# The queries' weights issued three places earlier in the load order of an attention and expert kernel

## The chip, the cores and the metric

The kernel runs as one program on the 8 cores of one Trainium2 chip. Each core computes 256 of the 2048 tokens of the output, and no core waits for another. The metric is device time in microseconds of the slowest core. Before the change three runs gave 268.5, 268.42 and 268.2, with a median of 268.42.

## The reference

The layer normalises 2048 tokens of width 128, then computes two branches from the normalised tokens and joins them:

```python
xn = _layernorm(x)
s = attention(xn)          # 16 heads of 64, scores + relative position bias, softmax, @ Wo
g = _silu(ffn(xn))         # 8 experts, two of them chosen per token, 128 -> 512 -> 128
x = x + s * g
```

In the attention, `q = xn @ Wq`, `k = xn @ Wk` and `v = xn @ Wv` are 128 by 1024 products, the bias depends only on the distance of the two tokens (32 buckets, saturated beyond 90), and the softmax runs over all 2048 keys. In the expert branch `h = relu(xf @ W1[e] + b1[e])` and `y = h @ W2[e] + b2[e]`, weighted by the gates of the two largest router logits.

## The kernel before

The heads are taken in 8 pairs. For each pair 8 steps run over the keys, 256 keys in a step: scores on TensorE, the near bias on VectorE, exp and the rounded high part on ScalarE, the low part on GpSimd, and the product with the tokens on TensorE. Products are split into a high and a low part, so most of them are three matmuls. That steady stage begins some 60 us into the span. What lies ahead of it is the setup: statistics and normalisation of all tokens, transposes of tokens and weights, queries and first keys, the bias by distance, and the eight experts.

Each engine runs its own instructions in the order of a table written by hand (`TENSOR_ORDER`, `SCALAR_ORDER`, `VECTOR_ORDER`, `POOL_ORDER`), and SyncE (SP) issues nearly all loads in the order of `LOAD_ORDER`. An engine that waits at one job holds up every job that stands behind it in its table. The jobs that matter here:

- `x_own.0`, `diffs.0`, `ident.0`: the core's own 256 tokens, the one-hot rows of the bias, the identity. They are issued first.
- `w1.e`: the first layer of expert e, 256 KB, rows of 2 KB (issued on L338). ScalarE rounds it (`w.0`, L855), VectorE takes the low part (`w_low.0`, L1061), and TensorE's `up.0` multiplies it.
- `x.0`, `x.1`: the two halves of all tokens, 512 KB each in rows of 512 bytes (L358). VectorE's `stats.0` (L996, L999) waits for the first half; then come ScalarE's square root (L806), VectorE's `scale.0` and the normalisation `norm.0` (L881 on ScalarE) and `norm.1` (on GpSimd), and TensorE's transposes of the tokens.
- `q.0`: the queries' weights, 512 KB in rows of 4 KB (L388, destination `PR`). TensorE's `a.0` (L532) transposes them and ScalarE saves the result (`a.0`, L820, destination `PH`).
- `store.0` (L364): SP writes the bias by distance to memory. It waits until ScalarE has saved both halves of it (`u.0` and `u.1`, L810), and the loads of the keys', values' and output weights stand behind it on SP.

VectorE's table begins `own.0 xq.0 w_low.0 stats.0 scale.0 stats.1`, ScalarE's begins `own.0 w.0 u.0 xq.0 stats.0 a.0 u.1 norm.0`. So the rounding of the first expert stands ahead of the statistics of the tokens on both engines, and the save of the queries' weights stands behind the square root of the statistics on ScalarE.

The waits that the loads release:

```python
act.wait_ge(w1_in[e % WR], 16 * (e // WR + 1))   # ScalarE, high_w, for w1.e
dve.wait_ge(rest_in[i], 16)                      # VectorE, stats, for x.i
pe.wait_ge(q_in, 16)                             # TensorE, turn_weights, i == 0, for q.0
```

Of the kernel before, what the change touches and what calls it, by code (L numbers as in the profile page):

```python
# [69 lines left out]
def jobs(text):  # L70

    return [(job.split(".")[0], int(job.split(".")[1])) for job in text.split()]
# [28 lines left out]
SCALAR_LOADS = jobs(  # L101
    "emb.0")
LOAD_ORDER = jobs(
    "x_own.0 diffs.0 ident.0 w1.0 x.0 q.0 x.1 far.0 b1.0 router_bias.0 router.0 w1.1 w2.0 w1.2 store.0 k.0 w2.1 "
    "w2.2 v.0 w1.3 o.0 tables.0 w2.3 w1.4 tables.1 w1.5 w2.4 w1.6 w2.5 w2.6 w1.7 w2.7 tables.2 row.0 b2.0")

TENSOR_STEPS = [jobs(step) for step in (
# [1268 lines left out]
```

## Time and profile before

| what | value |
|---|---|
| median of three runs | 268.42 us |
| the profiled execution | 269.08 us |
| its span on the slowest core (core 0) | 267.5 us |
| spans of the eight cores | 264.9 to 267.5 us |
| TensorE busy | 251.2 us, 94% of the span |
| VectorE, ScalarE, GpSimd busy | 73%, 72%, 65% |
| granted TensorE clock of core 0 | 0.995 |
| read from memory | 12.38 MB |

The span runs from the first to the last instruction of a core; the profiled execution's time is 1.58 us above the span of its slowest core. TensorE's share is an average over the whole program. The page's 40 slices show it at 9 tenths nearly everywhere after the first 15 us, while in the opening slices the DMA engines are busier than any compute engine.

### The profile page before, as it was taken

What the parts mean: (1) busy time and instruction counts of PE and PEld (TensorE: products, weight loads), DVE (VectorE), ACT (ScalarE), POOL (GpSimd) and SP (SyncE); (2) the same over time, 40 slices, a digit from 0 to 9 for tenths busy, and PEclk for the clock granted to TensorE, in tenths of its full rate; (3) what the DMA queues carried; (4) which work ended last, traced back from release to release, by engine and by line L of the source; (5) the groups of instructions that cost most, each with busy time, mean ns of one, the idle gap of its engine ahead of it and who ended that gap; (6) DMA issues with size and microseconds to landing.
All of it is one profiled execution on the core that took longest, in us unless ns stands there. A gap on an engine that the chain in (4) does not pass through costs nothing.

```text
span 267.5 us, 6247 instructions; the slowest of 8 cores (264.9 to 267.5 us)
## 1 busy us (share of the span) xinstructions
PE 251.2 (94%) x2422; PEld 205.2 (77%) x2422; DVE 191.9 (72%) x345; ACT 195.6 (73%) x270; POOL 173.2 (65%) x160
## 2 busy tenths in 40 slices
PE   3799799999899999999999999999999999989991
PEld 0187699998678888878887887788788888878881
DVE  3398976995991788389877987784778389818654
ACT  2259774846877787877977787977897877979850
POOL 2067500314698877987799789788978997791301
PEclk9999999999999999999999999999999999999997
DMA  6878934420020003000300030031000000000000
GB/s 106 228 186 265 230 99 120 117 89 1 1 82 9 1 2 86 3 1 2 89 0 2 10 80 0 2 74 16 0 2 2 2 2 0 2 0 4 4 0 20
DMA packets 17549, 13.00 MB, mean 49 GB/s; under 512 B 10040, under 2 KB 14912, under 8 KB 17520
## 3 DMA queue, kind: packets, MB, share of 16 engines
q1 hardware_dynamic: 15024, 12.53, 18.5%
q10 hardware_dynamic: 2496, 0.08, 0.6%
q8 instruction: 19, 0.31, 0.5%
q14 instruction: 10, 0.08, 0.1%
HBM read 12.38 MB, written 0.20 MB: 47 GB/s over the span
## 4 chain that ended last, share of the span: by engine, by line
PE 65%; DVE 9%; ACT 8%; DMA 7%; issue 6%; SPq 2%; ACTq 1%; POOL 1%; DVEq 0%
PE CT L690 21%; PE ST L658 8%; PE DB L658 6%; PE DB L741 6%; PE CT L609 4%; PE DB L690 4%; DMA xe<-in_x 4%; DMA PR<-in_wo 4%; DVE mx L1179 3%; ACT PR L925 3%; PE DB L724 3%; PE ST L663 2%; ACT PH L931 2%; PE DB L663 2%; PE ST L759 1%
## 5 line engine op out<-in xcount | busy, mean ns | idle before, releaser
L471 POOL TENSOR_TENSOR PL<-PR,PH 128x512 fp32r<-128x512 f32 x112 | 142.2, 1299 | 26.0 <-ACT PH L931 25.9
L931 ACT ACTIVATE PH<-PR 128x1024 fp32r<-128x1024 f32 x64 | 67.8, 1060 | 6.0
L1179 DVE TENSOR_REDUCE mx<-DB 128x4 f32<-128x1024 f32 x44 | 53.6, 1223 | 10.8 <-PE DB L724 10.0
L925 ACT ACTIVATE PR<-ST 128x1024 f32<-128x1024 f32 x33 | 33.8, 1026 | 17.9 <-DVE ST L1208 8.1
L690 PE MATMUL CT<-PH,xh 64*128 64x512 f32 x224 | 44.7, 395 | 0.0
L690 PE MATMUL CT<-PH,xl 64*128 64x512 f32 x224 | 44.0, 389 | 0.0
L690 PE MATMUL CT<-PL,xh 64*128 64x512 f32 x224 | 43.9, 388 | 0.0
L658 PE MATMUL ST<-Qh,K 64*128 64x256 f32 x240 | 25.1, 287 | 1.3 <-ACT PR L925 0.8
L1208 DVE TENSOR_TENSOR ST<-ST,edge 128x180 f32<-128x180 f32 x15 | 5.2, 349 | 27.6 <-PE ST L663 27.6
L658 PEld LDWEIGHTS ST<-Qh,K 64*128 64x128 f32 x240 | 19.6, 184 | 6.7 <-ACT PR L925 4.1
L690 PEld LDWEIGHTS CT<-PH,xl 64*128 64x128 f32 x224 | 21.1, 184 | 4.8
L690 PEld LDWEIGHTS CT<-PL,xh 64*128 64x128 f32 x224 | 21.1, 185 | 4.2
L925 ACT ACTIVATE PR<-DB 128x1024 f32<-128x1024 f32 x23 | 23.7, 1031 | 0.3 <-PE DB L663 0.2
L690 PEld LDWEIGHTS CT<-PH,xh 64*128 64x128 f32 x224 | 21.1, 184 | 3.7 <-DVE ctx_s L1234 1.1
L429 POOL TENSOR_TENSOR W1S<-W,W1S 128x512 fp32r<-128x512 f32 x4 | 5.1, 1278 | 20.6 <-ACT W1S L855 20.6
L461 POOL TENSOR_TENSOR acc<-acc,xe 128x256 f32<-128x256 f32 x13 | 10.2, 786 | 10.2 <-ACT xe L950 10.1
L1179 DVE TENSOR_REDUCE mx<-ST 128x4 f32<-128x1024 f32 x12 | 14.7, 1224 | 2.5 <-PE ST L724 2.3
L609 PEld LDWEIGHTS CT<-W,hT 128*128 128x128 f32 x128 | 15.3, 191 | 1.2 <-DVE y L1136 0.5
L609 PE MATMUL CT<-W,hT 128*128 128x128 f32 x128 | 15.9, 277 | 0.2
L658 PE MATMUL DB<-Qh,K 64*128 64x256 f32 x144 | 15.5, 294 | 0.0
L724 PE MATMUL DB<-K,Qh 64*128 64x512 f32 x68 | 13.8, 403 | 0.9 <-DVE W1S L1227 0.9
L658 PEld LDWEIGHTS DB<-Qh,K 64*128 64x128 f32 x144 | 11.3, 184 | 3.9 <-DVE W1S L1227 1.3
(222 smaller groups left out, 549.4 us busy)
## 6 DMA issues: line engine op xcount, KB each, us to landing
W<-in_w SPq DMA_DIRECT2D x16, 256.0 KB, 4.8
tab<-bias_by_distance SPq DMA_DIRECT2D x8, 384.0 KB, 3.4
edge<-bias_by_distance SPq DMA_DIRECT2D x16, 90.0 KB, 3.6
xe<-in_x SPq DMA_DIRECT2D x2, 512.0 KB, 10.4
PR<-in_wqT SPq DMA_DIRECT2D x1, 512.0 KB, 10.4
PR<-in_wkT SPq DMA_DIRECT2D x1, 512.0 KB, 5.3
PR<-in_wvT SPq DMA_DIRECT2D x1, 512.0 KB, 8.0
PR<-in_wo SPq DMA_DIRECT2D x1, 512.0 KB, 9.5
```

Source lines behind the costliest of these rows:

```text
L461: nc.gpsimd.tensor_tensor(acc[:, :, :], acc[:, :, :], scaled[:, h, :, :], ALU.add).then_inc(acc_added, 1)
L471: nc.gpsimd.tensor_tensor(PL[:, n % RS, :, h, :], PR[:, n % RP, :, h, :], raw(PH[:, n % RS, :, h, :]), ALU.subtract).then_inc(lo_done, 1)
L609: last = nc.tensor.matmul(YB[:, t * D:(t + 1) * D], hT[:, e % 2, j, t * P:(t + 1) * P], W2[:, e % WR, j, :], start=j == 0, stop=j == NJ - 1)
L658: nc.tensor.matmul(place[:, r * CH + i * NQ:r * CH + (i + 1) * NQ], keys[lane(r), tile], qs[lane(r), g, :], start=k == i == 0, stop=False, ...
L663: nc.tensor.matmul(place[:, r * CH:(r + 1) * CH], LIFT[lane(r), s, g:g + 1].to_broadcast([DK, P]), MR[lane(r), g % 2, :].unsqueeze(1).to_b ...
L690: last = nc.tensor.matmul(context(g)[:, r * CH:(r + 1) * CH], tokens_[lane(r), t, :], ps_[lane(r), :], start=t == k == 0, stop=t == NT - 1 ...
L724: nc.tensor.matmul(place[:, r * CH:(r + 1) * CH], Qh[lane(r), g + 1, t * P:(t + 1) * P], keys[lane(r), c % 2 * CH:(c % 2 + 1) * CH], start ...
L741: last = nc.tensor.matmul(place[:, c * CH:(c + 1) * CH], wk[lane(r), pair, :], xs[lane(r), cs], start=k == 0 and not second, stop=k == 2 a ...
L925: nc.scalar.activation(parts, view, ACT.Exp).then_inc(exp_done, 1)
L931: nc.scalar.activation(PH[:, n % RS, :, :, :], PR[:, n % RP, :, :, :], ACT.Copy).then_inc(hi_done, 1)
L1179: nc.vector.reduce_max(mx[:, :, t, 2 * c:2 * c + 2], place_of("max", j, g)[:, :].rearrange("p (h s k) -> p h s k", h=2, s=2), AX).then_inc ...
L1208: return nc.vector.tensor_tensor(part, part, table, ALU.add)
```

## The change

One job of SP's table is moved. `q.0` stood behind the first expert's first layer and the first half of the tokens, and it now stands ahead of both. Nothing is added or removed, and no other table is touched.

```diff
@@ -101,7 +101,7 @@
 LOAD_ORDER = jobs(
-    "x_own.0 diffs.0 ident.0 w1.0 x.0 q.0 x.1 far.0 b1.0 router_bias.0 router.0 w1.1 w2.0 w1.2 store.0 k.0 w2.1 "
+    "x_own.0 diffs.0 ident.0 q.0 w1.0 x.0 x.1 far.0 b1.0 router_bias.0 router.0 w1.1 w2.0 w1.2 store.0 k.0 w2.1 "
     "w2.2 v.0 w1.3 o.0 tables.0 w2.3 w1.4 tables.1 w1.5 w2.4 w1.6 w2.5 w2.6 w1.7 w2.7 tables.2 row.0 b2.0")
```

On SP, near the start of the program, the difference of the two orders reads as follows (`PR<-in_wqT` is `q.0`, `W<-in_w` is `w1.0`, `xe<-in_x` are the halves of the tokens):

```order
 L388 DMA tab<-in_diffs 32x1024
 L388 DMA ident<-in_ident 128x128
+L388 DMA PR<-in_wqT 128x1024
 L338 DMA W<-in_w 128x512
-L358 DMA xe<-in_x 128x8x128
-L388 DMA PR<-in_wqT 128x1024
-L358 DMA xe<-in_x 128x8x128
+L358 DMA xe<-in_x 128x8x128 x2
 L388 DMA far<-in_far 128x128
 L388 DMA b_s<-in_b 128x32
```

The load of 512 KB has moved up past 256 KB of expert weights and 512 KB of tokens; the second half of the tokens and all that follows keep their places.

ScalarE's order is the same before and after. At the same place of the program it reads (with what each row waits for; `W1S<-W` is `w.0`, the two `tab<-` rows are `u.0` and `u.1`, `sd<-va 128x8` the square root of `stats.0`, `PH<-DB` the save `a.0`, `xe<-xe` is `norm.0`):

```order
4 L855 ACTIVATE W1S<-W 128x512 [waits w1_in0]
5 L810 ACTIVATE tab<-DB 16x512 [waits u_ready]
6 L815 ACTIVATE xqTh<-DB 128x256 [waits xqT_ready]
7 L816 ACTIVATE xqT<-DB 128x256
8 L806 ACTIVATE sd<-va 128x8 [waits var_ready]
9 L820 ACTIVATE PH<-DB 128x512 [waits a_ready]
10 L810 ACTIVATE tab<-CT 16x512 [waits u_ready]
11 L881 ACTIVATE xe<-xe,shifts,rs 128x128 [waits scale_ready]
```

VectorE's order is the same too, and the row that waits for the first half of the tokens stands behind the low part of the first expert:

```order
13 L1032 TENSOR_TENSOR xqTl<-DB,xqTh 128x256 [waits xqT_saved,xqh_saved]
14 L1061 TENSOR_TENSOR W1S<-W,W1S 128x512 [waits w1_high]
15 L996 BN_STATS st<-xe 128x6 [waits rest_in0]
16 L996 BN_STATS st<-xe 128x6 x7
17 L999 BN_AGGR mv<-st 128x2 [waits dve_chain]
```

Nothing moved on these two engines; only the times at which their waits end can.

## Rows read from the trace of the kernel before

**Rows 1.** The page: the span, and the shares of the last-ending chain by line.

```profile
span 267.5 us, 6247 instructions; the slowest of 8 cores (264.9 to 267.5 us)
...
PE CT L690 21%; PE ST L658 8%; PE DB L658 6%; PE DB L741 6%; PE CT L609 4%; PE DB L690 4%; DMA xe<-in_x 4%; DMA PR<-in_wo 4%; DVE mx L1179 3%; ACT PR L925 3%; PE DB L724 3%; PE ST L663 2%; ACT PH L931 2%; PE DB L663 2%; PE ST L759 1%
```

**Rows 2.** The chain in order of time, core 0: start us, us, what.

```profile
2.67 9.60 DMA xe<-in_x
12.29 1.65 DVE st L996 x8
...
14.85 0.21 ACT sd L806
...
16.04 0.33 SPq L364
...
19.71 9.51 DMA PR<-in_wo
29.27 0.20 POOL v L414
...
59.40 0.56 ACTq L895
```

**Rows 3.** Waits, core 0, first 60 us: who for whom, total us, times, longest.

```profile
ACT W1S L855 <- DMA W<-in_w: 4.8, 2, 4.5
...
PEld DB L532 <- DMA PR<-in_wqT: 3.0, 1, 3.0
...
DVE st L996 <- DMA xe<-in_x: 0.6, 1, 0.6
```

**Rows 4.** Timeline, core 0: start us, us, engine, line, operation, idle before it.

```profile
2.20 0.43 SPq L338 DMA_DIRECT2D W<-in_w  x1
2.67 0.43 SPq L358 DMA_DIRECT2D xe<-in_x  x1
3.15 0.58 SPq L388 DMA_DIRECT2D PR<-in_wqT  x1
...
3.77 3.36 SPq L358 DMA_DIRECT2D xe<-in_x  x1
...
8.95 0.63 ACT L855 ACTIVATE W1S<-W 128x512 fp32r<-128x512 f32 x1 [4.50 <-DMA W<-in_w]
...
11.03 0.68 DVE L1061 TENSOR_TENSOR W1S<-W,W1S 128x512 fp32r<-128x512 f32 x1
...
12.29 1.64 DVE L996 BATCH_NORM_STATS2 st<-xe 128x6 f32<-128x128 f32 x8 [0.58 <-DMA xe<-in_x]
13.56 0.71 PEld L532 LDWEIGHTS DB<-ident,PR 128*128 128x128 f32 x4 [3.04 <-DMA PR<-in_wqT]
...
14.97 0.58 ACT L820 ACTIVATE PH<-DB 128x512 fp32r<-128x512 f32 x1
...
16.63 1.65 ACT L881 ACTIVATE xe<-xe,shifts,rs 128x128 f32<-128x128 f32 x4 [0.62 <-DVE shifts L1044]
```

**Rows 5.** The tokens' tile, core 0, first 40 us: time from issue to landing.

```profile
DMA to landing us min/median/max: 9.6/10.4/11.2
```

**Rows 6.** Timeline, core 1, the same places.

```profile
3.76 1.02 SPq L358 DMA_DIRECT2D xe<-in_x  x1
...
6.36 0.63 ACT L855 ACTIVATE W1S<-W 128x512 fp32r<-128x512 f32 x1 [1.67 <-DMA W<-in_w]
...
10.11 1.64 DVE L996 BATCH_NORM_STATS2 st<-xe 128x6 f32<-128x128 f32 x8 [0.23 <-DMA xe<-in_x]
11.41 0.73 PEld L532 LDWEIGHTS DB<-ident,PR 128*128 128x128 f32 x4 [0.62 <-DMA PR<-in_wqT]
...
56.94 1.86 SPq L376 DMA_DIRECT2D MR<-nm  x2
```

**Rows 7.** Spans and mean granted clock of cores 0 and 1.

```profile
core 0: 267.5 us, clock 0.995
core 1: 264.9 us, clock 0.999
```

## The prediction, made before the changed kernel ran

> **What bounds the kernel now.** I read the page first. TensorE carries most of the chain that ended last, but two transfers stand in it with 4% each, the tokens (`xe`) and the output weights (`PR<-in_wo`) [rows 1]. The chain in order of time says where. Its first long piece is the landing of the first half of the tokens: issued at 2.67, statistics on VectorE at 12.29. From there it goes to ScalarE's square root (14.85), SP's store of the bias (16.04), the output weights that SP issues behind it (19.71, landed 29.27), and on to the first row load at 59.40 [rows 2]. The reader is to see that up to 59 us the chain hangs on one event, the moment at which VectorE can begin `stats.0`.
>
> Then the waits of the first 60 us. ScalarE waited 4.5 us in one piece for the first expert's layer, TensorE's weight loads 3.0 us for the queries' weights, VectorE only 0.6 us for the tokens [rows 3]. The large waits are not the costly ones. VectorE's wait is short because ahead of it stood `w_low.0`, which itself comes late.
>
> The timeline gives the landings on core 0: expert layer 8.95, first half of the tokens 12.29, queries' weights 13.56 [rows 4]; the second half was issued at 3.77 and took 11.2 us, so it landed at 14.97 [rows 4, 5]. They land in the order of issue.
>
> Does a delay of that one event reach the end? Core 1 answers it. Its tokens landed at 10.11 against 12.29, 2.18 us earlier; its first row load came at 56.94 against 59.40, 2.46 earlier; its span is 2.6 us shorter [rows 2, 4, 6, 7]. Nothing between 12 and 267 us absorbed the difference, so I count a delay of `stats.0` one to one.
>
> **The change part by part.** The same 54 transfers are issued; SP's issues of these loads take 0.43 to 0.58 us each [rows 4], so the moves of issue times are half a microsecond and lie inside landings of 7 us and more. What changes is what lies ahead of what in the queue.
>
> *The first half of the tokens.* Before, it had the expert layer ahead of it. Now the queries' weights as well: exactly the set that had to be through before the queries' weights landed, at 13.56. If queue work is only re-ordered, the tokens land at 13.56 instead of 12.29: +1.27 us on core 0, +1.30 on core 1 (11.41 − 10.11) [rows 4, 6]. So 512 KB cost 1.27 us here, and the second half of the tokens 14.97 − 13.56 = 1.41. The other end is the gap between the expert layer and the first half of the tokens, also 512 KB: 12.29 − 8.95 = 3.34 on core 0, 3.75 on core 1 [rows 4, 6]. I take 1.27 for the tokens, since it is the row for just this pair.
>
> *The first expert's layer.* It has 512 KB more ahead of it. At the cheap price it lands at 8.95 + 1.27 = 10.22, at the dear one at 8.95 + 3.34 = 12.29, in the place that the tokens had. Two engines have it at the head of their tables: ScalarE does `w.0` ahead of the saves of `u.0` and the own tokens, and VectorE does `w_low.0` ahead of `stats.0`. From the landing to the end of `w_low.0` it was 11.03 + 0.68 − 8.95 = 2.76 us [rows 4]. So `w_low.0` ends at 12.98 (cheap) or 15.05 (dear). `stats.0` starts at the later of this and of 13.56. The slack of 0.58 us ahead of `stats.0` [rows 4] is what covers it now; the expert layer may slip 13.56 − 11.71 = 1.85 us before it takes over.
>
> The slow gap of 3.34 is not the tokens' own cost, as the second half, of the same shape, took 1.41. Up to some 12 us something holds the last engine up. The load moved into this stretch may be held up in part: halfway between 1.27 and 3.34 is 2.3, which gives an expert layer at 11.25 and `stats.0` at 14.01, +1.72. I take the middle between this and 13.56: `stats.0` at 13.8, **+1.5 us**.
>
> The Trainium skill has a rule on this, in "DMA: Bandwidth & Descriptors", section "Why small descriptors are slow (HBM only)": each packet costs about 3 cycles beside one for every 32 bytes. As an estimate from that page 512-byte rows would then be only 1.16 times as dear as 4 KB rows ((16 + 3) × 8 against 128 + 3), which would make 1.27 us into 1.5. The trace agrees for the second half (1.41) and not for the first (3.34), so small rows do not explain the slow gap, and by this rule the loads would be interchangeable and the cheap price would hold.
>
> *The queries' weights themselves.* They now land before 13.56, perhaps at 8 to 10.6. TensorE's `a.0` can start earlier, once `u.0` is saved (its bank). Nobody takes it up: ScalarE's save of `a.0` stands behind the square root of `stats.0` (14.97 behind 14.85) [rows 2, 4], and that root moves later. The 3.0 us wait of TensorE goes [rows 3], and in its place TensorE waits for the low part of the expert layer and then for normalised tokens. Gain on the path: 0.
>
> *What stands behind.* On ScalarE `a.0`, `u.1` and `norm.0` (16.63), on SP the store (16.04) with five weight loads behind it, all follow `stats.0` by fixed steps: 3.75 us to the store, 4.34 to `norm.0` [rows 2, 4]. They move by the same amount, as does the output weights' load, whose landing the chain passes through; the traffic ahead of it moves with it.
>
> Sum: +1.5 us. The profiled execution was 269.08, its span 267.5 [rows 1] with 1.58 us around it, and would become 269.0 + 1.58 = 270.6. That execution stands 0.66 above the median of the runs, so against the median the forecast is 268.42 + 1.5 = **269.9 us**, 0.56% slower.
>
> **The rivals.**
>
> *The expert layer takes over in full (slower still).* If the slow gap belongs to its time and not to the tokens, the last engine has passed only as many bytes at 12.29 as before; queries and expert layer together are then as much as expert layer and tokens were, so the expert layer lands at 12.29 and `stats.0` starts at 15.05: +2.76, 271.2 us. For it: the gap of 3.3 to 3.8 us on both cores and the fast ones behind it. Against it: the hold-up may belong to the transfers of small rows.
>
> *The tokens do not move (no difference).* If the last engine's hold-up is idle time of the queue, 1.27 us of large rows can fit inside 3.34 us of gap: tokens at 12.29, expert layer within its slack of 0.58, 268.4 us. For it: the second half of the tokens shows that 1.9 us of the gap were not work. Against it: the queries' weights follow the tokens by 1.27 on one core and 1.30 on the other, so the engine that was last was busy there, and the expert layer would have to slip less than 0.58 by a load of twice its size.
>
> *The hold-up goes (faster).* SP could not place the second half of the tokens for 3.36 us on core 0, but on core 1 after 1.02, and there the expert layer landed at 6.36 and the tokens at 10.11 [rows 4, 6]. The place is the head of the queue; the kernel's time is that of the cores held up there. If large rows at the head let all cores run like core 1, tokens land at 10.11 + 1.30 = 11.41 on the slowest core: −0.9, 267.5 us. It decides once core 0's second half is issued with a wait near 1 us. Against it: nothing in the trace ties the hold-up to the kind of row.
>
> *The queries' weights were the real bound (faster).* They bound TensorE on both cores. With tokens unmoved the path through `a.0` could gain, but the save sits 0.1 us behind the square root [rows 4], so at most 0.1: this falls together with the second rival.
>
> **How the numbers follow.** Differences within 0.2% (0.54 us) cannot be told from none by this measurement. Forecast (tokens or expert layer, +1.0 to +2.1): 0.50, 269.4 to 270.5. Expert layer in full (above +2.1): 0.22. Tokens nearly unmoved: 0.17, of which 0.04 lies above 0.54 us. Faster by the hold-up: 0.11, of which 0.01 within 0.2%. So slower 0.76, same 0.14, faster 0.10. The range goes from 268.6, into the second rival, to 271.3, which takes in the first one's 271.2; this leaves out most of the faster rival, half of the unmoved one, and what lies above.
>
> **What would show it.** Right: ScalarE's first `W1S` at 10.2 to 11.3 on core 0, `stats.0` at 13.5 to 14.1, the store at 17.3 to 17.8, the row load at 60.7 to 61.2, and the same spacing from `stats.0` to the row load (47.1 us) as before. TensorE's `a.0` ahead of 12.5. The expert layer in full: `W1S` near 12.3, VectorE's wait for `xe` gone, `w_low.0` directly ahead of `stats.0`. Unmoved: `stats.0` at 12.3. Hold-up gone: SP's issue of the second half near 1 us on all cores. The forecast is wrong in its base if the spacing from `stats.0` to 59.40 shrinks, as then something absorbed the delay.

## The result, and the profile after

The changed kernel took 270.84 us (median of 4 runs, 270.61 to 271.4) against 268.46 for the kernel before beside it; the ratio is 1.0068 with a 95% interval of 1.0036 to 1.0099. In a second comparison the ratio was 1.0095 (1.0064 to 1.0126). The quotient of the two medians is 1.0089 (2.4 us), inside both intervals. The forecast was 269.9 us, +1.5 us or 1.0056: the direction is as forecast, the size in the upper part of the range.

The page of the profiled execution (271.07 us), taken on core 5, the slowest; the PE and PEclk rows are 40 equal slices of the span in tenths:

```profile
span 269.5 us, 6247 instructions; the slowest of 8 cores (265.4 to 269.5 us)
...
PE   4859899999899999999999999999999999999991
...
PEclk9995999999999999999999999999999999999999
...
PE 74%; DVE 9%; ACT 7%; issue 4%; DMA 3%; ACTq 1%; SPq 1%; DVEq 0%
PE CT L690 25%; PE ST L658 8%; PE DB L658 7%; PE DB L741 6%; PE CT L609 4%; PE DB L690 4%; PE DB L724 3%; DMA W<-in_w 3%; PE ST L663 3%; DVE mx L1179 2%; PE DB L663 2%; PE ST L759 2%; ACT PR L925 1%; ACTq L895 1%; PE DB L494 1%
```

Two things stand out against [rows 1]. The chain has one transfer with a share worth naming, the expert layer (`W<-in_w`), where it had the tokens and the output weights, and in the fourth slice (20 to 27 us) the granted TensorE clock is about half. Spans and mean granted clock of three cores:

```profile
core 2: 265.4 us, clock 0.999
...
core 5: 269.5 us, clock 0.985
...
core 7: 267.1 us, clock 0.985
```

Core 0 had 0.995 and core 1 0.999 before [rows 7]. The timeline of the opening on core 5 (start us, us, engine, line, operation, idle before it), to be read beside [rows 4]:

```profile
3.13 1.06 SPq L358 DMA_DIRECT2D xe<-in_x  x2
...
10.50 0.63 ACT L855 ACTIVATE W1S<-W 128x512 fp32r<-128x512 f32 x1 [5.98 <-DMA W<-in_w]
11.03 0.57 ACT L810 ACTIVATE tab<-DB 16x512 f32<-16x512 f32 x1
11.51 0.36 ACT L815 ACTIVATE xqTh<-DB 128x256 fp32r<-128x256 f32 x1
11.75 1.09 PE L532 MATMUL DB<-ident,PR 128*128 128x128 f32 x4 [0.77 <-ACT tab L810]
11.78 0.36 ACT L816 ACTIVATE xqT<-DB 128x256 f32<-128x256 f32 x1
12.24 0.42 DVE L1032 TENSOR_TENSOR xqTl<-DB,xqTh 128x256 fp32r<-128x256 f32 x1 [6.08 <-ACT xqT L816]
12.58 0.68 DVE L1061 TENSOR_TENSOR W1S<-W,W1S 128x512 fp32r<-128x512 f32 x1
13.18 1.64 DVE L996 BATCH_NORM_STATS2 st<-xe 128x6 f32<-128x128 f32 x8
...
15.89 0.60 PE L532 MATMUL DB<-ident,PR 128*128 128x128 f32 x4
...
16.92 0.33 SPq L364 DMA_DIRECT2D bias_by_distance<-tab  x1
...
19.40 1.11 PE L578 MATMUL CT<-ident,xe 128*128 128x128 f32 x4 [2.91 <-ACT xe L881]
```

The row of the statistics has no idle time in brackets: VectorE no longer waits for the tokens, as it did for 0.58 us [rows 4]. It comes straight from `w_low.0` (the `W1S` row), which hangs on the expert layer's landing at 10.50. The tokens' own landing, from the tokens' tile on the same core:

```profile
DMA to landing us min/median/max: 9.0/9.7/10.5
```

The first half was issued at 3.13 and landed 9.0 later at the soonest, at about 12.1, a microsecond ahead of its use. On the four late cores the same view puts the first half at 12.1 to 12.7, on core 6 less than 0.1 us ahead of `stats.0`. And the tokens' transposes on TensorE (the last row) stand behind a gap of 2.91 us, where it was 0.65 on the loads of weights and 0.24 on the matmuls of core 0 before:

```profile
18.33 0.98 PE L578 MATMUL CT<-ident,xe 128*128 128x128 f32 x4 [0.24 <-ACT xe L881]
```

In the changed kernel's core 5, four transposes ahead of the gap took 0.60 us (15.89), after it they take 1.11.

The table gives the landing of the expert layer, the start of `stats.0`, and the time from there to SP's first row load, for all cores. In each of the three executions three or four cores get their first loads 1 to 2 us later than the others, and the slowest core is one of these; the text calls them late and the others early.

| kernel | expert layer, late cores | `stats.0`, late cores | `stats.0`, early cores | to row load, mean of 8 | cores recorded at clock 1.00 from 12 to 30 us |
|---|---|---|---|---|---|
| before | 8.2 to 9.0 | 11.8 to 12.4 | 10.0 to 10.3 | 47.0 | 8 |
| changed | 10.1 to 10.5 | 12.8 to 13.2 | 10.8 to 11.6 | 47.6 | 2 |
| changed, second time | 10.0 to 10.1 | 12.7 | 11.3 to 11.6 | 47.9 | 1 |

So the loss has two parts. On the late cores `stats.0` starts 0.7 and 0.5 us later on average (0.9 on the slowest core of the first execution). The way from there to the steady stage is 0.6 and 0.9 us longer on the mean of all eight cores. On the late cores alone it was 46.9 us before and is 47.8 and 47.9 now, up to 48.46 on core 5. The late cores show this part more cleanly, since an early core can lose time behind `stats.0` for another reason: core 6 before took 48.37 us at a recorded clock of 1.00. For the two slowest cores: 267.5 + (13.18 − 12.29) + (48.46 − 47.11) = 269.7, and 269.5 was measured.

### The profile page after: what moved, and what is told of

Its sections match the earlier page's. It is cut to its first block, busy times and chain, and to the rows that moved or that the text cites. A ratio compares the mean times of both kernels' runs of the same rounds, so it can differ in the third digit from the quotient of the medians.

```text
span 269.5 us, 6247 instructions; the slowest of 8 cores (265.4 to 269.5 us)
## 1 busy us (share of the span) xinstructions
PE 252.7 (94%) x2422; PEld 207.1 (77%) x2422; DVE 191.2 (71%) x345; ACT 195.8 (73%) x270; POOL 172.9 (64%) x160
## 4 chain that ended last, share of the span: by engine, by line
PE 74%; DVE 9%; ACT 7%; issue 4%; DMA 3%; ACTq 1%; SPq 1%; DVEq 0%
PE CT L690 25%; PE ST L658 8%; PE DB L658 7%; PE DB L741 6%; PE CT L609 4%; PE DB L690 4%; PE DB L724 3%; DMA W<-in_w 3%; PE ST L663 3%; DVE mx L1179 2%; PE DB L663 2%; PE ST L759 2%; ACT PR L925 1%; ACTq L895 1%; PE DB L494 1%
## 5 line engine op out<-in xcount | busy, mean ns | idle before, releaser
L1179 DVE TENSOR_REDUCE mx<-DB 128x4 f32<-128x1024 f32 x44 | 53.6, 1223 | 10.8 <-PE DB L724 10.0
L609 PEld LDWEIGHTS CT<-W,hT 128*128 128x128 f32 x128 | 16.6, 206 | 1.0 <-DVE y L1136 0.5
L609 PE MATMUL CT<-W,hT 128*128 128x128 f32 x128 | 17.0, 290 | 0.1
L461 POOL TENSOR_TENSOR acc<-acc,xe 128x256 f32<-128x256 f32 x13 | 10.1, 780 | 10.1 <-ACT xe L950 10.0
L1179 DVE TENSOR_REDUCE mx<-ST 128x4 f32<-128x1024 f32 x12 | 14.7, 1225 | 2.5 <-PE ST L724 2.3
L724 PE MATMUL DB<-K,Qh 64*128 64x512 f32 x68 | 13.8, 403 | 0.9 <-DVE W1S L1227 0.9
L658 PEld LDWEIGHTS DB<-Qh,K 64*128 64x128 f32 x144 | 11.3, 184 | 3.9 <-DVE K L1227 1.3
```

The costliest lines, as they stand in the source:

```text
L461: nc.gpsimd.tensor_tensor(acc[:, :, :], acc[:, :, :], scaled[:, h, :, :], ALU.add).then_inc(acc_added, 1)
L609: last = nc.tensor.matmul(YB[:, t * D:(t + 1) * D], hT[:, e % 2, j, t * P:(t + 1) * P], W2[:, e % WR, j, :], start=j == 0, stop=j == NJ - 1)
L658: nc.tensor.matmul(place[:, r * CH + i * NQ:r * CH + (i + 1) * NQ], keys[lane(r), tile], qs[lane(r), g, :], start=k == i == 0, stop=False, ...
L724: nc.tensor.matmul(place[:, r * CH:(r + 1) * CH], Qh[lane(r), g + 1, t * P:(t + 1) * P], keys[lane(r), c % 2 * CH:(c % 2 + 1) * CH], start ...
L1179: nc.vector.reduce_max(mx[:, :, t, 2 * c:2 * c + 2], place_of("max", j, g)[:, :].rearrange("p (h s k) -> p h s k", h=2, s=2), AX).then_inc ...
```

## The experiments

Three theories went into them. ROUNDING: the expert layer, through the jobs that stand ahead of the statistics, sets `stats.0`. QUEUE: the tokens' landing, moved by the bytes ahead of it, sets it. CLOCK: the longer gap of TensorE halves its granted clock, and the work behind the gap is slower. The kernel before ran beside each. The first four ran on one chip, the last four on another, so ratios are compared across the two groups and times are not. Each fence shows only the part of a table that changes.

**The queries' weights between the expert layer and the tokens.**

```diff
-ident.0 q.0 w1.0 x.0 x.1
+ident.0 w1.0 q.0 x.0 x.1
```

> The load order is that of the kernel before with one swap: queries' weights between the first expert's layer and the first half of the tokens (w1.0 q.0 x.0 x.1). Three theories. ROUNDING: the first expert's layer, through its rounding on ScalarE and its low part on VectorE, sets the start of stats.0 in the changed kernel; here the layer lands as in the kernel before (6.3 to 9.0 us), so stats.0 starts at the landing of the tokens. QUEUE: the tokens' landing sets it; they have the same loads ahead of them as in the changed kernel, so they land at 10.7 to 12.2 and stats.0 starts there. CLOCK: the long gap of TensorE ahead of the tokens' transposes halves the granted clock for some 6 to 8 us and this costs 1 to 1.5 us after stats.0. If ROUNDING and CLOCK carry the loss, stats.0 at 12.2 or earlier on the slow cores and a time of 268.5 to 269.5; if QUEUE carries it, stats.0 near 13 and 270 to 270.8. The gap of TensorE ahead of the tokens' transposes is about 1 to 2 us; under CLOCK a core whose granted clock stays at 1.00 has 46.6 to 47.1 us from stats.0 to the first row load, as before.

Measured: 270.21 us, ratio 1.0037 (1.0011 to 1.0062). The expert layer was early again (8.4 to 8.9 on the late cores), and `stats.0` on the late cores started at 11.5 to 12.0, as in the kernel before, though the tokens had the same loads ahead of them as in the changed kernel. So the QUEUE price of 1.27 us is not there on the cores that count. Early cores did wait for their tokens, 1.3 to 1.5 us on three of them, and started at 10.0 to 11.2, where the early cores before started at 10.0 to 10.3: on them the load ahead had a price. The time is above what ROUNDING and CLOCK named, in part because the kernel before read 269.37 beside it, and in part since I had taken the clock to be safe here: only one core of eight kept 1.00, and the way to the row load was 47.5 us on average. On the late cores it was 47.8 us, against 46.9 before: with `stats.0` in its old place, this part of the loss stands alone. The gaps ahead of the tokens' transposes were 1.2 to 3.7 us.

**The rounding of the expert layer behind the saves of the own tokens.**

```diff
-SCALAR_ORDER: own.0 w.0 u.0 xq.0 stats.0 a.0
+SCALAR_ORDER: own.0 u.0 xq.0 w.0 stats.0 a.0
```

> The changed kernel, with ScalarE's rounding of the first expert's layer (w.0) behind the saves of u.0 and of the own tokens (xq.0) instead of ahead of them. ROUNDING: the low part of the layer on VectorE then ends about 1.5 us after its landing instead of 2.7, so stats.0 starts 0.9 to 1.1 us earlier on every core (at 12.1 instead of 13.2 on the slowest, where the tokens landed at about 12.1), and the time falls from 270.8 to about 269.8. QUEUE (tokens bind): no change of stats.0 and 270.8. CLOCK alone: the gap of TensorE ahead of the tokens' transposes shortens by the same 1 us, from 2.0 to 3.0 to about 1 to 2 us, so some cores keep the clock and the time may fall to 269.

Measured: 270.32 us, ratio 1.0039 (1.0011 to 1.0068). The timeline of core 0, a late one and the slowest:

```profile
10.28 0.63 ACT L855 ACTIVATE W1S<-W 128x512 fp32r<-128x512 f32 x1 [2.97 <-DMA W<-in_w]
10.95 0.69 DVE L1061 TENSOR_TENSOR W1S<-W,W1S 128x512 fp32r<-128x512 f32 x1 [3.11 <-ACT W1S L855]
12.13 1.65 DVE L996 BATCH_NORM_STATS2 st<-xe 128x6 f32<-128x128 f32 x8 [0.49 <-DMA xe<-in_x]
```

The layer landed as late as in the changed kernel, its low part ended 1.36 us later instead of 2.76, and VectorE waits for the tokens again. `stats.0` starts at 12.0 to 12.6 on the late cores, 0.7 us earlier and behind a wait for the tokens: in the changed kernel ROUNDING did set it. The tokens, with the queries' weights ahead of them, land as in the kernel before (12.0 to 12.6 against 11.8 to 12.4, a mean of 12.2 in both). The clock stayed below 1.00 on five cores, and the way to the row load was 47.9 us. The ratio is lower than that of the changed kernel, but its interval overlaps both of those, so the gain is read from `stats.0` and not from the time.

**Four more pairs of constant products in TensorE's gap.**

```diff
-TENSOR_ORDER: a.0 up.0 a.1 x.0 warm.3
+TENSOR_ORDER: a.0 up.0 a.1 warm.4 warm.5 warm.6 warm.7 x.0 warm.3
```

> The changed kernel, with four more pairs of constant bf16 products on TensorE between the transposes of the queries' weights (a.1) and those of the tokens (x.0), some 1.7 to 3 us of work whose result nothing reads, in a gap of 1.2 to 3.0 us. ROUNDING and QUEUE: nothing depends on it, stats.0 where it was, 270.8 or up to 0.5 more where the products outlast the gap. CLOCK: the granted clock stays at 1.00 through 16 to 26 us on all cores, the spacing from stats.0 to the first row load falls from 47.8 to 48.5 to the 46.6 to 47.1 us of the kernel before, and the time falls by 1 to 1.5, to 269.3 to 269.8.

Measured: 270.01 us, ratio 1.0027 (1.0007 to 1.0047). Two rows from the timeline of core 1, the slowest, and one of its stretches (us, PE, PEld, DVE, ACT and POOL busy, granted clock, DMA share, GB/s):

```profile
16.39 1.89 PE L512 MATMUL CT<-MR 128*128 128x512 bf16 x8
...
19.11 0.66 PE L578 MATMUL CT<-ident,xe 128*128 128x128 f32 x4 [0.82 <-ACT xe L881]
...
20.00:26.00 6.00, 5.39 (x40) 4.49 (x40) 5.42 (x26) 5.90 (x14) 3.18 (x4) 1.00 0.94 268
```

The same stretch of the changed kernel's core 5, and of core 0 of the kernel before:

```profile
20.00:26.00 6.00, 6.00 (x28) 5.57 (x27) 4.11 (x17) 4.49 (x11) 1.90 (x3) 0.51 0.95 246
```

```profile
20.00:26.00 6.00, 5.62 (x43) 4.81 (x43) 5.58 (x30) 5.90 (x13) 4.16 (x5) 1.00 0.93 274
```

At clock 0.51, near the lower of the two levels (1.2 GHz), TensorE is busy without a break and gets 28 matmuls done; at 1.00 (2.4 GHz) it does 40 to 43 and has time left. The stretch does not hold the same matmuls on all three; the same four transposes of the tokens take 1.11 us on core 5 and 0.66 on core 1. With the filler all eight cores had 1.00, and the way to the row load was 46.9 us on average, as before the change (46.8 on the late cores). `stats.0` was as late as in the changed kernel (12.7 to 13.2), so the two parts are separate: work that nobody reads, put in a gap, took the second part away. The time is above the 269.3 to 269.8 that CLOCK expected, but the kernel before read 269.37 beside it; in ratio the loss fell from 1.0068 or 1.0095 to 1.0027, which is 1.1 to 1.8 us. The interval overlaps the first of these two and lies clear of the second.

The Trainium skill ("TensorE: Matmul & The Clock Gate", section "HAM oscillation — how this bites in real kernels") says that a wait for data can put the array back to its throttled clock, so that the tile behind it starts slow. The trace agrees: 2.91 us of waiting on core 5, then 0.51 from 20 to 26 us.

**The control: the kernel before with the rounding later.** The same edit of ScalarE's table, in the kernel before.

> Control: the kernel before with the same move on ScalarE (w.0 behind xq.0). Before, VectorE waited 0.2 to 0.9 us for the tokens after the low part, so ROUNDING and QUEUE both expect stats.0 where it was and 268.4, within 0.5. TensorE's up.0 can start about 1 us earlier, which lengthens the gap ahead of the tokens' transposes from 0.7 to up to 1.9 us: under CLOCK some cores may lose clock and the time may rise by up to 1 us.

Measured: 269.72 us, ratio 0.9999 (0.9967 to 1.003). The low part ended at 9.2 to 9.8 us, VectorE waited 0.2 to 2.1 us for the tokens, and nothing was gained. `stats.0` on the late cores started at 11.2 to 11.8. All cores are recorded at 1.00, with gaps of at most 1.0 us ahead of the tokens' transposes. So the edit brings nothing where the expert layer is early. The load order is that of the kernel before, and yet the tokens of the late cores landed 0.7 us earlier (a mean of 11.5 against 12.2): by so much do landings of single executions differ, and a difference of that size between two profiles is not a price.

**Both edits in the changed kernel, beside the changed kernel itself.** First the kernel as changed:

> The changed kernel, unedited, beside the three that follow, so that they can be compared on one chip. All theories: a ratio to the kernel before of 1.005 to 1.009; five to seven of eight cores with a granted clock below 1.00 between 12 and 30 us; the expert layer landing at 8 to 9 or near 10.3 us; VectorE never waiting for the tokens ahead of stats.0.

Measured: 271.67 us, ratio 1.0095 (1.0064 to 1.0126); seven cores below 1.00. Core 0, the slowest, over the same stretch:

```profile
20.00:26.00 6.00, 6.00 (x30) 5.85 (x29) 4.21 (x17) 4.66 (x11) 2.94 (x4) 0.54 0.98 313
```

Then with the rounding later and the four pairs of products in the gap:

> The changed kernel with both edits: the rounding of the first expert's layer behind the saves of the own tokens on ScalarE, and four more pairs of constant products on TensorE in the gap ahead of the tokens' transposes. ROUNDING plus CLOCK (the two together are the loss): stats.0 waits for the tokens again at 10.2 to 12.6, the granted clock is 1.00 on all cores, the spacing to the first row load is 46.6 to 47.3 on most cores, and the ratio to the kernel before is 1.000 to 1.002. A third cause (a price of the moved load somewhere else) would leave 1.003 or more.

Measured: 269.74 us, ratio 1.0012 (0.998 to 1.0044), an interval that does not touch that of the changed kernel beside it. Core 0, the slowest:

```profile
9.68 0.63 ACT L855 ACTIVATE W1S<-W 128x512 fp32r<-128x512 f32 x1 [1.96 <-DMA W<-in_w]
10.35 0.69 DVE L1061 TENSOR_TENSOR W1S<-W,W1S 128x512 fp32r<-128x512 f32 x1 [2.10 <-ACT W1S L855]
12.32 1.64 DVE L996 BATCH_NORM_STATS2 st<-xe 128x6 f32<-128x128 f32 x8 [1.28 <-DMA xe<-in_x]
14.31 1.89 PE L512 MATMUL CT<-MR 128*128 128x512 bf16 x8
...
18.13 0.66 PE L578 MATMUL CT<-ident,xe 128*128 128x128 f32 x4 [1.93 <-ACT xe L881]
```

`stats.0` at 11.9 to 12.3 on the late cores, clock 1.00 on all, 47.1 us to the row load on average. With the move of the load left in place, its loss is gone within what can be told; the interval leaves room for up to 0.44%. ROUNDING and CLOCK together account for it. A gap of 1.93 us is still there on core 0, as long as that ahead of core 0's transposes in the changed kernel, whose clock was 0.83 from 20 to 26 us. The difference is the filler ahead of it, so the length of that one gap alone does not decide.

The profiles so far agree on both parts, as means over the late cores. `stats.0` is at 12.7 to 13.0 in the three in which the expert layer is late and rounded first (the changed kernel twice, and with the filler), and at 11.5 to 12.2 in the five others. The way to the row load is 46.7 to 46.9 us in the four in which all cores are recorded at 1.00, and 47.8 to 48.1 in the four others.

**The tokens first.** The opposite of the change, in the kernel before, with the rounding later.

```diff
-ident.0 w1.0 x.0 q.0 x.1
+ident.0 x.0 w1.0 q.0 x.1
-VECTOR_ORDER: own.0 xq.0 w_low.0 stats.0 scale.0
+VECTOR_ORDER: own.0 xq.0 stats.0 w_low.0 scale.0
```

> The opposite order: the kernel before with the first half of the tokens ahead of the expert layer (x.0 w1.0 q.0 x.1), stats.0 ahead of w_low.0 on VectorE, and the rounding behind the saves of the own tokens on ScalarE. The tokens then have 256 KB less ahead of them. By queue bytes they land 0.65 us earlier (half of 1.27 for 512 KB). stats.0 would start at 9.4 to 11.7; TensorE still has to wait for the queries' weights at 11.4 to 13.7, does up.0 and a.1 behind them until 15.6 to 17.8, so about 0.5 us of it can be taken up: ratio 0.998. If what holds the late cores up is a matter of time and not of bytes, the tokens do not land earlier and the ratio is 1.000.

Measured: 269.73 us, ratio 1.0017 (0.9996 to 1.0038): my 0.998 was wrong. Core 1, a late one:

```profile
11.62 1.65 DVE L996 BATCH_NORM_STATS2 st<-xe 128x6 f32<-128x128 f32 x8 [2.85 <-DMA xe<-in_x]
...
12.24 0.63 ACT L855 ACTIVATE W1S<-W 128x512 fp32r<-128x512 f32 x1 [4.00 <-DMA W<-in_w]
13.54 0.72 PEld L532 LDWEIGHTS DB<-ident,PR 128*128 128x128 f32 x4 [3.27 <-DMA PR<-in_wqT]
...
14.06 0.68 DVE L1061 TENSOR_TENSOR W1S<-W,W1S 128x512 fp32r<-128x512 f32 x1
```

The statistics start early (9.4 to 11.6 over the cores), but the expert layer's low part now ends at 14.7 here, so `up.0` starts at 14.8 and TensorE reaches the tokens' transposes at 18.37, where it was before (18.33 on core 0). On this core, which of the three loads is late only chooses the engine that waits. The slowest core of this execution is another one, core 7 (268.7 us against 266.3 of core 1): its statistics started at 10.49, its chain goes through the landing of the output weights at 28.7, and its clock was 0.75 from 30 to 36 us. No run here takes that loss apart.

**The dose doubled.** The keys' weights, another 512 KB in rows of 4 KB, also ahead of the expert layer, with the rounding later. `k.0` leaves its old place behind `store.0`.

```diff
-ident.0 q.0 w1.0 x.0 x.1
+ident.0 q.0 k.0 w1.0 x.0 x.1
```

> The dose doubled: the changed kernel with the keys' weights (another 512 KB in rows of 4 KB) also ahead of the expert layer, and the rounding behind the saves of the own tokens, so that the landing of the tokens is visible at VectorE's wait. QUEUE (each 512 KB ahead of the tokens costs 1.27 us): stats.0 on the late cores 1.2 to 1.5 us later than with the one load ahead (12.0 to 12.6 there), at 13.3 to 14.0; on the early cores 11.5 to 12.3. HOLD-UP (the last engine stands still for a fixed time and takes large rows in it for little): the second load fills what the first left free, and the tokens move by 0.5 or less. The expert layer lands a further 1 to 1.3 us later either way, near 11.5 on the late cores. Time 271 to 272 under QUEUE with the clock's loss, 270.3 to 270.8 under HOLD-UP.

Measured: 272.82 us, ratio 1.0132 (1.01 to 1.0164). Core 2, the slowest:

```profile
11.55 0.63 ACT L855 ACTIVATE W1S<-W 128x512 fp32r<-128x512 f32 x1 [3.42 <-DMA W<-in_w]
12.21 0.69 DVE L1061 TENSOR_TENSOR W1S<-W,W1S 128x512 fp32r<-128x512 f32 x1 [3.55 <-ACT W1S L855]
14.30 1.65 DVE L996 BATCH_NORM_STATS2 st<-xe 128x6 f32<-128x128 f32 x8 [1.40 <-DMA xe<-in_x]
```

The tokens set `stats.0` at 13.6 to 14.3 on the late cores, a mean of 14.0 against 12.2 with one load ahead. So the second 512 KB cost 1.8 us. The first had cost nothing against the kernel before (mean 12.2) and 0.7 against the control (mean 11.5), which is no more than two executions of one load order differ by. HOLD-UP as I had stated it, 0.5 us or less for the second load, falls, and QUEUE falls for the first on the late cores. The opening behaves as if it had room there for most of one load; each dose rests on one or a few profiled executions. On the early cores the second load cost 1.3 us (10.6 to 12.0 on average).

## Why the prediction held in direction, and where its steps missed

*Reading the chain, and one to one to the end.* The head of the chain was the right place, and the loss made there did arrive: the slowest core's span is 2.0 us longer for 0.9 + 1.35 us lost in the opening, less 0.25. The path behind `stats.0` was another one, though. The store moved with it as forecast (16.92 − 13.18 = 3.74 us), but the chain no longer goes through it and the output weights: it goes over the normalised tokens to TensorE's slow transposes at 19.40. The test that I had named, the spacing of 47.1 us from `stats.0` to the row load, failed: it rose to 47.6 and 47.9 on average. I had said that a shorter spacing would show my base wrong; it got longer.

*The tokens land 1.27 us later.* This step failed on the cores that count. With the rounding out of the way they land at 11.9 to 12.6 on the late cores, against 11.8 to 12.4 in the kernel before and 11.2 to 11.8 in the control: 0 to 0.7 us. I had taken the gap of 1.27 between the landings of tokens and queries' weights as the price of the bytes between them. The rows fit the reason given in the rival "the tokens do not move", that large rows put ahead go through in time in which the last DMA engine stands still anyway; no run shows that engine standing still. On this term the rival was nearer. The doubled dose shows that a price like mine, 1.8 us, holds for the next load.

*The expert layer lands at 10.2 to 11.3 and its low part may take over.* The landing came at 10.1 to 10.5 on the late cores: right, at the cheap end. The 2.76 us of ScalarE and VectorE work behind it was right as well; its low part ended at 13.26 on core 5. Of my two candidates for `stats.0` this one came last, on core 5 by a microsecond, and it started at 13.2 where I took 13.8. The rival of the expert layer in full had the mechanism but not the price: 15.05 was not reached. The measured time, 2.4 us above the kernel before by the medians, nevertheless lies in the band that I had given to that rival (above +2.1), and by the ratio (+1.8) in that of the forecast; the time alone could not have told them apart.

*The queries' weights: gain 0.* The gain was 0, as said: TensorE did `a.0` at 11.75 instead of 13.56 and nobody took it up. What the step left out is its cost. Work that TensorE did just ahead of the tokens' transposes was pulled up, and the wait moved from ahead of `a.0`, where the engine still ran slowly (four transposes in 1.11 us), to a place where on most cores it had reached its full clock and lost it again. I wrote that TensorE would wait there and priced the wait at nothing. This is the term that was missing from the sum: 0.9 to 1.0 us on the late cores.

*The hold-up goes.* The sign that I had named for this rival appeared: SP issued the two halves of the tokens in 1.06 us together on every core, where the second half alone had taken 3.36 on core 0. The time did not fall. SP's wait had moved to the next load, as core 5 shows, and was 3.9 to 6.7 us there over the eight cores:

```profile
4.23 6.30 SPq L388 DMA_DIRECT2D far<-in_far  x1
```

The sign was badly chosen: with a load moved ahead, the place at which SP has to wait is one load further on.

*The sum.* +1.5 was 1.5 for `stats.0` and 0 for what follows. Measured on the late cores were 0.5 to 0.7 on average (0.9 on the slowest) and 0.9 to 1.0. That the size is near the forecast is luck: an overpriced term and a missing one offset each other.

## What to carry to other kernels

When a load is moved ahead, look at every load that it passes, and for each at what stands behind its first consumer: a small load that was early may hold an engine's queue ahead of the work on the path. A wait that is pulled out of one place comes back at another; if TensorE is what waits, read the granted clock of the next stretch, since here 3.0 us of waiting cost nothing where the clock was still low, and 2 to 3 us of it cost about one where it was high or about to rise. The gap between two landings need not be the price of a load; on the late cores here the first dose cost less than the gap of 1.27 us and the second more, so it pays to try two.

## What the runs showed of the hardware that I had not expected

In seven of the ten profiles exactly one core of each of the pairs 0 and 1, 2 and 3, 4 and 5, 6 and 7 is late in its first loads, by 1.1 to 2.8 us where the expert layer or the tokens land. In two more this holds for three of the four pairs, and with the tokens first for one. The late ones were 0, 3, 5, 7 in the kernel before (tokens at 11.8 to 12.4 against 10.0 to 10.3), 1, 3, 5, 6 in the changed one, 0, 2, 5, 6 with both edits. Which one it is changes from run to run. The Trainium skill ("HBM Reference", section "Specifications (TRN2)") says that the two cores of a pair share the bandwidth of a stack, which would make the hold-up of the late core the time in which its neighbour is served. No run here took the neighbour's traffic away, so this stays an inference.

The record of the granted clock is not enough. It reads 1.00 from the start, yet on core 0 of the kernel before four transposes take 1.11 us at 13.56 and 0.63 at 23.11:

```profile
13.56 1.11 PE L532 MATMUL DB<-ident,PR 128*128 128x128 f32 x4 [2.13 <-DMA PR<-in_wqT]
...
23.11 0.63 PE L532 MATMUL DB<-ident,PR 128*128 128x128 f32 x4
```

In the changed kernel core 3 is recorded at 0.998 over its span, but its transposes of the tokens took this long, after a gap of 1.88 us:

```profile
15.74 1.06 PE L532 MATMUL DB<-ident,PR 128*128 128x128 f32 x4
18.68 1.12 PE L578 MATMUL CT<-ident,xe 128*128 128x128 f32 x4 [1.88 <-ACT xe L881]
...
25.53 0.60 PE L532 MATMUL DB<-ident,PR 128*128 128x128 f32 x4
```

Four transposes took 1.06 us ahead of the gap, 1.12 behind it, and 0.60 only at 25.53: by its durations this core had not reached the higher level ahead of its gap, so there was no fall to record. It lost as much as its neighbours (48.04 us to the row load). So the durations show a slow stretch that the record of the clock does not.
